# GpSimd's order within a slot, the spacing of its row moves, and the memory of the first expert block

### What does this kernel compute?

```python
xn = layernorm(x)                                  # x: 32 sequences x 256 tokens x 128
out = x + attention(xn) + experts(xn)              # both from the same xn

# attention: 16 heads of 64, a learned bias that depends on the distance
logits = q @ k.T / sqrt(64) + mask + einsum('bhtn,ntp->bhtp', R, D)   # R = xn @ Wr + br, 10 per head
a = softmax(logits) @ v @ Wproj + bproj

# experts: 8 of them, 128 -> 512 -> 128, each token goes to its best two
val, idx = top_k(xn @ router_w.T, 2);  w = softmax(val)
mixed = sum(w[k] * (gelu(xn @ w1[idx[k]].T + b1[idx[k]]) @ w2[idx[k]].T + b2[idx[k]]) for k in (0, 1))
```

### What does the change do?

Four edits. In a slot GpSimd now does `norms` first, then all row moves of that slot, then, in a sequence's first slot, `round_weights`; before, one move stood ahead of `norms` (in slots 1 to 3 of a sequence) and `round_weights` ahead of the moves. The moves are dealt 1, 3, 3, 3 to a sequence's slots instead of evenly, from slot 17 instead of 19 (spread). The first expert input block gets memory of its own, and `first_rows` is issued in slot 1 instead of slot 2 of sequence 17, its rows ahead of the second weights. In the prologue the load of w2 and the fill of skew are issued ahead of the copies into `basis`.

```diff
-        xb_hi = sb("xb_hi", [P, 2, BANK], F32R)
-        xb_lo = sb("xb_lo", [P, 2, BANK], F32R)
+        xb_hi1 = sb("xb_hi1", [P, BANK], F32R)
+        xb_lo1 = sb("xb_lo1", [P, BANK], F32R)
+        top[0] = logit_at
...
         w1raw = sb("w1raw", [P, 2, RAW1])
+        xb_hi0 = sb("xb_hi0", [P, BANK], F32R)
+        xb_lo0 = sb("xb_lo0", [P, BANK], F32R)
+        xb_hi, xb_lo = (xb_hi0, xb_hi1), (xb_lo0, xb_lo1)
...
-        SPREAD_FROM, SPREAD_DS = 19, 4 * (HALF - 1) + 1 - 19
-        FETCH_FROM, FETCH_DS = 4 * HALF + 1, DS - 2 - (4 * HALF + 1)
-        spread_at = [SPREAD_FROM + m * SPREAD_DS // (TILES * TOP) for m in range(TILES * TOP)]
-        fetch_at = [FETCH_FROM + m * FETCH_DS // (TILES * TOP) for m in range(TILES * TOP)]
+        MOVES = (1, 3, 3, 3)
+
+        def moves_from(q):
+
+            at_q = [q + n for n in range(DS - q) for _ in range(MOVES[(q + n) % QUADS])]
+            return at_q[:TILES * TOP]
+
+        spread_at, fetch_at = moves_from(4 * 4 + 1), moves_from(4 * HALF + 1)
...
+            sp.dma_start(w2_raw[:, :, :], w2.rearrange("e h f -> h e f")).then_inc(w2_in, 16)
+            sp.wait_ge(fill_made, 1)
+            sp.dma_start(skew_rows(0, 0, H, P, P, ROW),
+                         fill[:, :].unsqueeze(1).broadcast_to([P, H, P])).then_inc(filled, 16)
             sp.wait_ge(brev_split, 2)
             sp.wait_ge(basis_zero, 1)
             for part, src in enumerate((brev_hi, brev_lo, brev_hi)):
...
-            sp.wait_ge(fill_made, 1)
-            sp.dma_start(skew_rows(0, 0, H, P, P, ROW),
-                         fill[:, :].unsqueeze(1).broadcast_to([P, H, P])).then_inc(filled, 16)
-            sp.dma_start(w2_raw[:, :, :], w2.rearrange("e h f -> h e f")).then_inc(w2_in, 16)
...
                 others(4 * i + 1)
+                if i == HALF - 1:
+                    first_rows()
                 positions(i, POSITIONS_OWN[2:])
                 others(4 * i + 2)
                 if more:
                     positions(i + 1, POSITIONS_AHEAD[:2])
-                    if i == HALF - 1:
-                        first_rows()
...
                 first_weights(0, 0)
-                first_weights(1, 1)
-                second_weights(0, 0)
                 for n in range(XR):
                     sp.wait_ge(spread[n], TILES * TOP // XR * 16)
                 for b in range(3):
                     block_rows(b, b)
+                first_weights(1, 1)
+                second_weights(0, 0)
...
-                    if heads:
-                        if d > 0:
-                            moves(4 * i + d, 0)
                     if here(i, d - 1, heads, start):
                         pool.wait_ge(inv_made, i * QUADS + d)
                         norms(i, d - 1, 0)
                         norms(i, d - 1, 1)
-                    if heads and 4 * i + d < BLOCKS:
-                        add_bias(4 * i + d)
+                    if heads:
+                        if 4 * i + d < BLOCKS:
+                            add_bias(4 * i + d)
+                        moves(4 * i + d)
                     if d == 0 and heads and more:
                         round_weights(i + 1)
-                    if heads:
-                        if d == 0:
-                            moves(4 * i, 0)
-                        moves(4 * i + d, 1)
```

More of the change, by code:

```diff
@@ L395, in build @@
         DS = 4 * B
-        SPREAD_FROM, SPREAD_DS = 19, 4 * (HALF - 1) + 1 - 19
-        FETCH_FROM, FETCH_DS = 4 * HALF + 1, DS - 2 - (4 * HALF + 1)
-        spread_at = [SPREAD_FROM + m * SPREAD_DS // (TILES * TOP) for m in range(TILES * TOP)]
-        fetch_at = [FETCH_FROM + m * FETCH_DS // (TILES * TOP) for m in range(TILES * TOP)]
+        MOVES = (1, 3, 3, 3)
[3 more added lines that the diff above has]
+        spread_at, fetch_at = moves_from(4 * 4 + 1), moves_from(4 * HALF + 1)
+        assert spread_at[-1] < 4 * HALF - 3 and fetch_at[-1] < DS - 3
         rows_at = [spread_at[4 * j] for j in range(TILES // 2)]
@@ L514, in zero_block, with zero_pads @@
                 sp.dma_start(zero_v[n, :, :, :], zeros).then_inc(zeroed, 16)
-            def zero_pads(first_expert):
+            def zero_pads(experts_of):
                 sp.wait_ge(owner_made, 1)
-                for e in (first_expert, first_expert + 1):
+                for e in experts_of:
                     row = sp.value_load(pad_row[0:1, e:e + 1], min_val=0, max_val=PLACES * BANK)
@@ L550, in others @@
                         zero_block(n)
-                if 14 <= q < 14 + NX // 2:
-                    zero_pads(2 * (q - 14))
+                if 14 <= q < 17:
+                    zero_pads(range(3 * (q - 14), min(3 * (q - 13), NX)))
                 for n in range(BLOCKS):
@@ L791, in norms, with moves @@
                                             ALU.mult, ALU.mult).then_inc(norm_made, 1)
-            def moves(q, part):
-                rows = moves_at(spread_at, q)
-                for m in rows[:1] if part == 0 else rows[1:]:
+            def moves(q):
+                for m in moves_at(spread_at, q):
                     spread_row(m)
-                rows = moves_at(fetch_at, q)
-                for m in rows[:1] if part == 0 else rows[1:]:
+                for m in moves_at(fetch_at, q):
                     fetch_row(m)
@@ L983, in high_part @@
                 wait_from(act, hid_psum, (b - 1) * FC)
-                nc.scalar.copy(xb_hi[:, u, :], ps[:, XB_BANK[u], :]).then_inc(xb_high, 1)
+                nc.scalar.copy(xb_hi[u][:, :], ps[:, XB_BANK[u], :]).then_inc(xb_high, 1)
             deviations(0, 0, 16)
@@ L1349, in low_x @@
                 wait_from(dve, hid_psum, (b - 1) * FC)
-                nc.vector.tensor_tensor(xb_lo[:, u, :], ps[:, XB_BANK[u], :], xb_hi[:, u, :].bitcast(F32),
+                nc.vector.tensor_tensor(xb_lo[u][:, :], ps[:, XB_BANK[u], :], xb_hi[u][:, :].bitcast(F32),
                                         ALU.subtract).then_inc(xb_low, 1)
@@ L1457, in expert_in @@
                     product(ps[:, H_BANK[c], :], ((w1b[:, u, f], w1b[:, u, FF + c * P:FF + (c + 1) * P]),
-                                                  (xb_hi[:, u, :], xb_lo[:, u, :]))).then_inc(hid_psum, 1)
+                                                  (xb_hi[u][:, :], xb_lo[u][:, :]))).then_inc(hid_psum, 1)
             def expert_out(b, u, k):
```

### What does the profiler show before the change?

One profiled execution on the slowest core, in us unless ns is written; L12 is line 12 of the kernel. 1 busy time (PEld: TensorE's weight loads), 2 busy tenths in 40 slices (PEclk: granted clock), 3 DMA queues, 4 the chain that ended last, 5 costly groups with the idle time before them and its releaser, 6 DMA issues. The chain is left out here.

```text
span 1426.3 us, 34890 instructions
## 1 busy us (share of the span) xinstructions
PE 1315.0 (92%) x10589; PEld 1108.5 (78%) x10589; DVE 892.6 (63%) x3652; ACT 948.8 (67%) x2967; POOL 866.3 (61%) x1637
## 2 busy tenths in 40 slices
PE   5789998899999999998899999999999999999997
PEld 2478886787777777776799999987787787777775
DVE  5478886677677767776111221127787777777775
ACT  2477776677777767776444445447777777777774
POOL 6456665777777777775223322327777777777673
PEclk9899999999999999999899999999999999999999
DMA  7687777667766766776556555637777777777772
GB/s 236 196 241 206 227 220 217 199 199 220 201 191 199 206 201 191 205 205 195 156 167 168 162 163 165 170 97 199 200 209 201 195 205 205 207 204 212 198 213 63
DMA packets 456609, 274.95 MB, mean 193 GB/s; under 512 B 21180, under 2 KB 436839, under 8 KB 456424
## 3 DMA queue, kind: packets, MB, share of 16 engines
q1 hardware_dynamic: 448232, 255.92, 63.4%
q0 software_dynamic: 8192, 16.79, 3.9%
HBM read 124.19 MB, written 133.19 MB: 180 GB/s over the span
## 5 line engine op out<-in xcount | busy, mean ns | idle before, releaser
L926 ACT ACTIVATE prob<-logit,low 128x128 f32<-128x128 f32 x1024 | 401.7, 395 | 39.8 <-DVE low L1265 28.4
L1265 DVE CUSTOM_DVE_ANT_0 logit<-ps,extra 128x128 f32<-128x128 f32 x1024 | 255.3, 286 | 73.3 <-PE ps L1541 46.5
L788 POOL TENSOR_SCALAR prob<-prob,inv 128x128 f32<-128x128 f32 x512 | 189.3, 370 | 170.2 <-DVE inv L1282 168.6
L1247 DVE TENSOR_TENSOR probT<-ps,keep 128x512 f32<-128x512 f32 x256 | 175.8, 687 | 80.0 <-PE ps L1528 77.6
L916 ACT COPY qk<-ps 128x512 f32<-128x512 f32 x256 | 150.3, 587 | 100.6 <-PE ps L1439 72.5
L1541 PEld LDWEIGHTS ps<-qk 64*128 64x128 f32 x2048 | 167.0, 188 | 59.1 <-issue 47.2
L1528 PE MATMUL ps<-ident,prob 128*128 128x128 f32 x1024 | 156.8, 275 | 53.6 <-POOL prob L790 53.0
L1541 PE MATMUL ps<-qk 64*128 64x256 f32 (+1 forms) x2048 | 203.4, 338 | 0.0
L1560 PE MATMUL ps<-probT,val 128*64 128x256 f32 (+1 forms) x2048 | 196.0, 334 | 3.5 <-DVE acc L1325 3.5
L926 ACT ACTIVATION_READ_ACCUMULATOR prob<-logit,low 128x1 f32 x1024 | 194.4, 190 | 0.0
L790 POOL TENSOR_SCALAR prob<-prob,inv 128x128 f32<-128x128 f32 x512 | 188.1, 367 | 0.0
(11 more groups left out here) (185 smaller groups left out, 2610.5 us busy)
## 6 DMA issues: line engine op xcount, KB each, us to landing
skew<-gst SPq DMA_DIRECT2D x384, 256.0 KB
extra<-skew SPq DMA_DIRECT2D x256, 256.0 KB, 3.3
w2b<-w_d SPq DMA_DIRECT2D x39, 320.0 KB, 3.4
rT<-r_hi SPq DMA_DIRECT2D x128, 80.0 KB
w1raw<-w_d SPq DMA_DIRECT2D x39, 258.0 KB, 2.8
placed<-x_place SPq DMA_DIRECT2D x39, 256.0 KB, 3.2
y_place<-yrow SPq DMA_DIRECT2D x39, 256.0 KB, 2.2
rT<-r_lo SPq DMA_DIRECT2D x64, 80.0 KB
```

Of the source, the lines that this page charges most:

```text
L788: nc.gpsimd.tensor_scalar(prob[:, h, 0:P], prob[:, h, 0:P], inv[:, h, 0:1], 1.0, ALU.mult, ALU.mult).then_inc(norm_made, 1)
L926: ins = nc.scalar.activation(prob[:, h % PB, cols], logit[:, h % LB, cols], ACT.Exp, scale=-1.0, bias=low[:, h % LB, t:t + 1], accum_out=t ...
L1247: nc.vector.tensor_tensor(probT[:, h:h + 2, 0:2 * P], src, keep[:, 0:2 * P].unsqueeze(1).broadcast_to([P, 2, 2 * P]), ALU.mult)
L1265: ins = nc.vector.tensor_tensor_reduce(out=logit[:, h % LB, cols], in0=ps[:, b + n, cols], in1=extra[:, h, cols], scale=1.0, scalar=BIG, o ...
```

### What were the times without the change?

| | us |
|---|---|
| time, median of 3 | 1433.98 (1433.4 to 1434.38) |
| profiled execution: its own time / its span | 1427.99 / 1426.3 |
| busy: PE, DVE, ACT, POOL | 1315.0, 892.6, 948.8, 866.3 |
| `norms`, L788 and L790, mean of one | 370 ns and 367 ns |
| row moves, L769 and L780, mean of one | 1002 ns and 991 ns |
| a sequence without row moves, 134.34 to 165.82: length / PE busy | 31.48 / 31.48 |
| one with them, 303.01 to 335.82: length / PE busy | 32.81 / 31.27 |
| one with them, 368.30 to 402.18: length / PE busy | 33.88 / 31.08 |

### What was predicted before the run?

The prediction took TensorE to bound the attention sequences. From 1434 us it took off 53 for the transposes' wait and added 6 given back, 1387; with a little of another wait uncovered, 1390 us, range 1378 to 1408.

### Did it help?

New time over old: 0.9602, so faster.

| | before | after |
|---|---|---|
| time, median of 4, us | 1434.18 (1433.4 to 1436.44) | 1377.7 (1376.06 to 1378.57) |
| ratio after / before, 95% interval | | 0.9602 (0.9586 to 0.9619) |
| profiled execution: own time / span, us | 1427.99 / 1426.3 | 1376.06 / 1373.7 |
| PE busy; span less PE busy, us | 1315.0; 111.3 | 1316.0; 57.7 |
| transposes waiting for scaled probabilities | 53.0 in 27 waits | 2.2 in 4 waits |

The account below looks back on a forecast made before the run.

Parts of the forecast that it names:

- What bounds the kernel: Attention sequences: TensorE bounds them; sequences with row moves are longer only by transposes waiting for GpSimd's scaled probabilities, 53.0 us.
- Where the time is lost: A sequence's second slot: two or three moves between r rounding and norms; the new order removes 53 us at most.
- The give-back of 6 us: Last slot overfull, so the next sequence's norms start about a microsecond late: 0.2 us for each of 28 sequences.
- The rival in which GpSimd comes 2 us late to every first slot: Three-move bursts after norms give back all 53 us, plus 5 us lost at experts' start: 1439 us; chance of slower 0.03.
- another wait uncovered: Behind the removed transposes' wait, a little of another wait appears, taking the forecast from 1387 to 1390 us.
- The experts' start and the prologue, counted as zero: Experts' start: earlier rows remove a 5.5 us wait, but xb_lo's 5.9 us hangs on skew writes; prologue moves the same bytes.
- The forecast delay of the last bias unit of sequence 17: Before the experts' start: the earlier loads delay this unit by about 5 us, within the part counted as zero.

### Why was the prediction right in its cause and wrong in its size?

The main cause of the gain is GpSimd's order in a sequence's first slots. Rounding the bias weights r waits for a ScalarE copy, 2.40 us in this sequence of the kernel before:

```profile
310.76 0.61 POOL L728 CAST r_hi<-r_raw 80x512 fp32r<-80x512 f32 x1 [2.40 <-ACT r_raw L886]
```

With rounding ahead of the row moves, the two or three moves of the first slot, 1.3 us each, began only after it. With one more of the second slot they stood ahead of that slot's scaling of the probabilities (the norms), and TensorE's transposes waited for these: 53.0 us in 27 waits. After the change 2.2 us are left. Moving the rounding call behind the moves, with nothing else changed, took the kernel to 1381.29 us and that wait to 6.4 us.

- **What bounds the kernel: right.** The prediction said that the whole difference between sequences with and without moves is the wait of the transposes for scaled probabilities. TensorE's busy time stayed (1315.0 and 1316.0 us), the wait fell by 50.8 us, the span by 52.6 us. The Trainium skill, "Perfetto Trace Analysis", section Optimization Strategies, advises for a matmul engine that idles behind others to work on the engines that block it; this case agrees, since GpSimd was busy only 61% of the span and was still what held TensorE.
- **Where the time is lost: right.** The prediction put it in the second slot, between the end of rounding and the norms. With the norms merely moved ahead of their own slot's moves the kernel took 1396.7 us and kept 22.4 us of the wait, so the moves of the slot before were most of the stack. The prediction spoke of two or three moves in it; GpSimd's timeline has three or four in every sequence that has moves in its first two slots, but for the two next to the experts (two and one). The waits count them: with four moves between rounding and norms the transposes waited 2.7 to 2.8 us, with three 1.5 us, with two 0.2 to 0.3 us. This holds alike in the kernel before, with the norms first alone and with the moves dealt 1, 3, 3, 3 alone. Each move beyond the second adds its own 1.3 us. What the first two cost, the slack takes: before the experts, norms that started 1.6 us after the inverse cost TensorE 0.25 us.
- **The give-back of 6 us: this step failed.** The prediction took 0.2 us for each of 28 sequences, because in the last slot moves, norms and splitting are more than a slot holds and the next norms would start a microsecond late against a slack of 1 us. The lateness is there before the experts, 0.9 to 1.2 us in 11 sequences, but the slack held: in one that was 1.18 us late the fourth norm ended at 306.57 and the transposes started at 306.64 without a wait. In none of these 11 did the transposes wait. Behind the experts ten of 13 norms started 0.1 us after the inverse, the others 0.7 and twice 1.4 us, and behind these three no transposes waited either. The rival in which GpSimd comes 2 us late to every first slot and the whole gain is given back came nowhere. The 2.2 us that are left are one wait of 0.7 us ahead of the first row move and three of 0.4 to 0.6 us where the norms had started 0.1 us after the inverse. A lateness smaller than the slack costs nothing, and it was charged with a mean cost all the same. Net wait: 47 us less forecast, 50.8 measured.
- **The 3 us for "another wait uncovered": this failed too.** No row had shown one. TensorE's remaining idle time fell by a further 2.8 us instead of growing (53.6 less 50.8).
- **The experts' start and the prologue, counted as zero: right.** With the GpSimd edits and the grouped clears, but the old start and prologue, the kernel took 1376.88 us, the whole change 1377.7. The forecast delay of the last bias unit of sequence 17 by about 5 us is there: VectorE waited 5.08 us for `extra`, and TensorE 3.1 us behind VectorE a little later. With the old start VectorE had no such wait. VectorE's line in the timeline after:

```profile
642.29 0.29 DVE L1268 CUSTOM_DVE_ANT_0 logit<-ps,extra 128x128 f32<-128x128 f32 x1 [5.08 <-DMA extra<-skew]
```

  What was won on the rows (a wait of 5.5 us became 0.7) was mostly spent on that: TensorE's waits there are 8.1 us in all, before 11.4. No cost of the new prologue is shown: the third split of xq starts at 103.91 instead of 100.66 us, but the fourth at 135.95 instead of 134.34 us, and with the old prologue the fourth lies anywhere between 133.72 and 138.47 us.
- **Passed over: the clears of the pad rows.** The prediction did not speak of them. Starting the moves in slot 17 instead of 19 makes them wait for the last pad clears; with the clears left as before, one wait of 10.6 us appeared, and the kernel took 1384.23 us. The grouping of clears that came with the change avoided it.
- **The rest of the miss.** The forecast was 44 us less, the medians say 56.3 (1433.98 to 1377.7). 3.8 us are the give-back and 3 us the uncovered wait. Another 1.8 us is what the span lost beyond the transposes' wait, and the remaining 3.7 us no trace shows: the profiled execution before was 6 us under its median (1427.99 to 1433.98), the one after 1.6 us (1376.06 to 1377.7). So the median had some us to lose that the trace of before did not hold. One thing goes with it: among 14 further runs of the kernel before, the five with a mean granted TensorE clock of 0.976 to 0.978 took 1435.9 to 1440.2 us, the nine with 0.981 to 0.985 took 1428.5 to 1435.6 us, and the profiled one had 0.984. The clock of the timed runs that give the median is not on record, so the cause of these 3.7 us stays open.

### What carries over to other kernels?

On an engine that serves others in program order, put what must wait for a late input behind work that is ready, and look at what stands between the late item and the next thing that somebody waits for: one call moved behind two or three others was worth 3.7% here. Edits that cut the same stack do not add: rounding last alone brought 3.7%, norms first alone 2.7%, the dealing alone 2.4%, and all of them with the rest of the change 4.0%. Before charging a lateness, compare it with the slack at the reader; before moving work to an earlier start, look at what its first instance waits for.

### What did the runs show that was not expected?

A single wait at a start can cost as much as a third of the steady waits: with the moves dealt 1, 3, 3, 3 from slot 17 and nothing else changed, the first row move stood 17.93 us until two clears, issued only from 222.15 us on, were done, and TensorE stood 16.9 us behind it.

An indirect move of 128 rows takes GpSimd 0.94 to 1.08 us (the first of a kernel up to 1.24), and where one follows another the next starts 0.29 to 0.32 us later, in every kernel of this study. The Trainium skill, "DMA: Bandwidth & Descriptors", section "SWDGE vs HWDGE vs iDMA", says that for DMAs issued from GpSimd software computes the descriptors. The engine's time on each move fits that; what it does in that time no trace here shows.
